# An SSM block with a quantised FFN: W_out centred over its outputs, the normalised rows kept, one addition a tile

## The chip, the core and the metric

One core of one Trainium2 chip runs the whole program. The time is that of one execution on the device, in microseconds (us); several executions are given by their median. TensorE multiplies matrices into PSUM, VectorE, ScalarE and GpSimd (POOL in the profile, VectorE is DVE, ScalarE is ACT) work on rows, SyncE (SP) issues most transfers. Each engine works through its own list of instructions in order and waits for semaphores that others raise.

## What is computed

x is 4 batches of 1024 tokens of 256 features, in fp32. The inner width is 512.

```python
xn = layernorm(x)                                   # each token
# state-space block on xn
xz = einsum('bsd,ed->bse', xn, W_in);  x_inner, z = split(xz, 2)
x_conv = silu(causal_conv4(x_inner) + conv_b)       # over tokens
s_C = second half of einsum('bsd,nd->bsn', x_conv, W_x)
h[t] = 0.95 * h[t-1] + x_conv[t]                    # scan over tokens
y = h * einsum('bsn,dn->bsd', s_C, exp(B_log)) * silu(z)
resid = xn + einsum('bsd,od->bso', y, W_out)
attn = (resid - mean(resid)) * rsqrt(var(resid) + 1e-5) * ln_g + ln_b
# ffn on xn: blocks of 32 scaled and rounded to a 6-bit grid
ffn = quantised(xn) @ quantised(weight).T + bias
out = x + attn + ffn
```

## The kernel before

A batch is 1024 tokens on 128 partitions: 8 tiles of 128 tokens by 256 features, in two halves of 4. `x_in` holds the rows of three batches (XS = 3), so batch 3 uses the place of batch 0. Matrix products are made in three passes with operands split into a high and a low part, which keeps fp32 accuracy.

The work is software pipelined by hand. In step s the engines treat batch s (`here`), finish batch s-1 (`prev`) and prepare batch s+1 (`nxt`). Steps -1, 0, 3 and 4 are written out, steps 1 and 2 are two turns of a loop on every engine (`Fori(1, LAST)` in `every_step`). In each step an engine runs its operations in the order that its function `step` lists, so a late operation holds up all behind it on that engine.

The part around the change:

- TensorE's `out_tile(b, t)` (L833) fills one PSUM bank (2 banks, used in turn): columns 256 to 511 with the FFN product and its bias (L843 is the first multiplication), columns 0 to 255 with the W_out product (L853 to L861). It may start when the tile two before it was taken (`obank_free`).
- VectorE's `take` (L1059) reads the bank twice: L1065 forms `rs` = xn + W_out product (xn made again as x * rstd1; the missing mean term is the same for the whole token and drops out of the second norm) with its row sum, L1068 forms `fx` = FFN product + x.
- ScalarE's `square` (L664) sums the squares around the mean, `moments` makes the mean and the variance, GpSimd's `rstd_2` (L437) the power -1/2 and `nmr2` = -mean * rstd. ScalarE's `norm_2` (L692) normalises, GpSimd's `scale_g` (L454) multiplies by ln_g, and VectorE's `finish` (L1072, L1081) adds `rs` into `fx`, in halves of a batch (128x1024). SP's `store` (L348) writes a half out, from `fx`. The last half is done in pairs of tiles (`rstd_2_pair`, `norm_2_pair`, `finish_pair`), shared by ScalarE and VectorE.
- `x_in` is only read. The load of batch 3 into the place of batch 0 (L359) waits until all tiles of batch 0 were taken.
- VectorE's step begins with `token_stats(nxt, 0)` (L932, L938), which waits for the rows of the next batch, and goes on with `conv_tap1(here, 2)`, `scan(here, 1)`, `conv_tap2(here, 3)`, `conv_tap1(here, 3)`, `take_tile(prev, 2)`, `take_tile(prev, 3)`. It ends with `scan(nxt, 0)`, `finish(prev, 1)`. TensorE's step has `out_tile(prev, 4)`, then `s_product(here)` (L808, L816), which waits for the four silu of `x_conv`.
- GpSimd's `gate(nxt, 0)` (L407, L411) multiplies the scan of channel block 0 by silu(z).
- In step -1 ScalarE makes `w_out_hi` (L576) and GpSimd `w_out_low` (L485) from the loaded W_out, which lies in `fx`.

Of the kernel before, what the change touches and what calls it, by code (L numbers as in the profile page):

```python
# [42 lines left out]
P = 128  # L43
# [18 lines left out]
def build(nc, x, w_in, conv_w, conv_b, w_x, b_log, w_out, ln_g, ln_b, ffn_w, ffn_b, out):  # L62
# [13 lines left out]
    with ExitStack() as ctx:  # L76
# [31 lines left out]
        x_in = sb("x_in", [P, XS, NT, DM])  # L108
# [4 lines left out]
        rstd1 = sb("rstd1", [P, XS, NT])  # L113
        nmr1 = sb("nmr1", [P, NT])
        rstd1_now = sb("rstd1_now", [P, NT])
        xn = sb("xn", [P, NT, DM])
# [18 lines left out]
        rs = sb("rs", [P, NT, DM])  # L135
        fx = sb("fx", [P, NT, DM])
        rsum = sb("rsum", [P, NT])
        nmu2 = sb("nmu2", [P, NT])
# [3 lines left out]
        nmr2 = sb("nmr2", [P, NT])  # L142
# [7 lines left out]
        w_in_f = rs[:, :, :].rearrange("p (k a) n -> p k (a n)", k=KM)  # L150
        w_out_f = fx[:, 0:4, :]
        w_ffn_nat = fx[:, 4:6, :]
        w_tmp = fx[:, 6:8, :]
# [26 lines left out]
        stored = [sem(f"stored{i}") for i in range(2)]  # L180
# [4 lines left out]
        w_in_lo_ready = sem("w_in_lo_ready")  # L185
        w_out_hi_ready = sem("w_out_hi_ready")
# [12 lines left out]
        w_ffn_hi_ready = sem("w_ffn_hi_ready")  # L199
        bias_ready = sem("bias_ready")  # L200
# [7 lines left out]
        rstd1_kept = sem("rstd1_kept")  # L208
# [35 lines left out]
        r_done = sem("r_done")  # L244
        obank_free = sem("obank_free")
        nmu2_ready = sem("nmu2_ready")
# [3 lines left out]
        nmr2_ready = sem("nmr2_ready")  # L250
        norm_ready = sem("norm_ready")
        scaled_ready = sem("scaled_ready")
        out_ready = sem("out_ready")
        pair_scaled = sem("pair_scaled")
        pair_done = sem("pair_done")
        pair_norm_act = sem("pair_norm_act")
        pair_norm_dve = sem("pair_norm_dve")
# [6 lines left out]
        PAIRS = [slice(NT - HT, NT - HT + 2), slice(NT - 2, NT)]  # L264

        def pair_count(i):
            return 2 * LAST + 2 + i
# [44 lines left out]
        def of_half(op):  # L312

            def run(b, g):
                if exists(b) and not (is_last(b) and g == 1):
                    op(b, g)
            return run
# [14 lines left out]
        def _(sp):  # L332
# [3 lines left out]
            for g in range(2):  # L336
                sp.dma_start(x_in[:, 0, tiles(g), :], x_tiles(0, g * HT, HT)).then_inc(in0_loaded[g], 16)
# [6 lines left out]
            for b in range(1, XS):  # L344
                sp.dma_start(x_in[:, b, :, :], x_tiles(b, 0, NT)).then_inc(x_loaded, 16)
                sp.wait_ge(x_loaded, 16 * b)

            def store(b, g):  # L348

                sp.wait_ge(out_ready, 2 * b + g + 1)  # L350
                sp.dma_start(out[b, half(g), :].rearrange("(t p) d -> p t d", p=P),
                             fx[:, tiles(g), :]).then_inc(stored[g], 16)


            for g in range(2):
                sp.nop().then_inc(stored[g], 16)

            sp.wait_ge(obank_free, 2 + NT)
            sp.dma_start(x_in[:, 0, :, :], x_tiles(XS, 0, NT)).then_inc(x_loaded, 16)  # L359
            with sp.Fori(0, LAST) as b:  # L360
                for g in range(2):
                    store(b, g)
            for i, pair in enumerate(PAIRS):
                if i == 1:
                    store(LAST, 0)
                sp.wait_ge(pair_done, i + 1)
                sp.dma_start(out[LAST, pair.start * P:pair.stop * P, :].rearrange("(t p) d -> p t d", p=P),
                             fx[:, pair, :]).then_inc(stored[1], 16)
            sp.wait_ge(stored[0], 16 * (NB + 1))
            sp.wait_ge(stored[1], 16 * (NB + 2))  # L370
# [3 lines left out]
        def _(pool):  # L374
# [8 lines left out]
            @of_batch  # L383
            def rstd_1(b, g):

                cols = tiles(g)
                n = 2 * b + g + 1
                wait(pool, ve1_ready, n)
                pool.tensor_tensor(rstd1_now[:, cols], ve1[:, cols], minus_half[:, cols], ALU.pow).then_inc(rstd1_ready, 1)
                wait(pool, rstd1_ready, n)  # L390

                wait(pool, xn_ready, NT * (b - 1) + HT * (g + 1))
                wait(pool, nm1_ready, n)
                pool.tensor_tensor(nmr1[:, cols], nm1[:, cols], rstd1_now[:, cols], ALU.mult).then_inc(nmr1_ready, 1)

                pool.tensor_copy(rstd1[:, b % XS, cols], rstd1_now[:, cols]).then_inc(rstd1_kept, 1)  # L396
# [39 lines left out]
            @of_half  # L436
            def rstd_2(b, g):  # L437
                cols = tiles(g)
                wait(pool, nmu2_ready, 2 * b + g + 1)
                wait(pool, ve2_ready, 2 * b + g + 1)  # L440
                pool.tensor_tensor(rstd2[:, cols], ve2[:, cols], minus_half[:, 0:HT], ALU.pow).then_inc(rstd2_ready, 1)
                wait(pool, rstd2_ready, 2 * b + g + 1)
                pool.tensor_tensor(nmr2[:, cols], nmu2[:, cols], rstd2[:, cols], ALU.mult).then_inc(nmr2_ready, 1)

            def rstd_2_pair(i):
                cols = PAIRS[i]
                pool.wait_ge(nmu2_ready, pair_count(i))
                pool.wait_ge(ve2_ready, pair_count(i))
                pool.tensor_tensor(rstd2[:, cols], ve2[:, cols], minus_half[:, 0:2], ALU.pow).then_inc(rstd2_ready, 1)
                pool.wait_ge(rstd2_ready, pair_count(i))  # L450
                pool.tensor_tensor(nmr2[:, cols], nmu2[:, cols], rstd2[:, cols], ALU.mult).then_inc(nmr2_ready, 1)

            @of_batch
            def scale_g(b, g):  # L454

                if not is_last(b):
                    scale_g_half(b, g)

            def scale_g_half(b, g):
                cols = tiles(g)  # L460
                wait(pool, norm_ready, NT * b + HT * (g + 1))
                pool.tensor_tensor(rs[:, cols, :], rs[:, cols, :],
                                   g_row[:, :].unsqueeze(1).broadcast_to([P, HT, DM]), ALU.mult).then_inc(scaled_ready, 1)
# [38 lines left out]
            def step(s):  # L502
# [9 lines left out]
                if first(nxt):  # L512
                    w_out_low()
                dequantise(here, 0)
# [15 lines left out]
            rstd_2_pair(0)  # L530
            scale_g_half(LAST, 0)
            rstd_2_pair(1)

        @block.scalar
        def _(act):
# [35 lines left out]
            def w_x_and_out_high():  # L571
# [3 lines left out]
                act.wait_ge(w_out_loaded, 16)  # L575
# [8 lines left out]
            def normalise(b, g):  # L584

                wait(act, nmr1_ready, 2 * b + g + 1)
                wait(act, rstd1_kept, 2 * b + g + 1)

                wait(act, tn_ready, 2 * (b - 1) + g + 1)
                wait(act, xq_ready, 2 * (b - 1) + g + 1)  # L590
                for t in range(g * HT, (g + 1) * HT):
                    act.activation(xn[:, t, :], x_in[:, b % XS, t, :], ACT.Identity, bias=nmr1[:, t:t + 1],  # L592
                                   scale=rstd1[:, b % XS, t:t + 1]).then_inc(xn_ready, 1)
# [63 lines left out]
            @of_half  # L657
            def squares(b, g):

                for t in range(g * HT, (g + 1) * HT):  # L660
                    square(b, t)
                moments(b, tiles(g))

            def square(b, t):  # L664

                wait(act, r_done, NT * b + t + 1)
                if t >= 2:
                    wait(act, sq_done, NT * b + t - 1)
                act.activation(sq_out[:, t % 2, :], rs[:, t, :], ACT.Square, bias=rsum[:, t:t + 1], scale=-float(DM),  # L669
                               accum_out=ssq[:, t:t + 1]).then_inc(sq_done, 1)  # L670

            def moments(b, cols):

                act.activation(nmu2[:, cols], rsum[:, cols], ACT.Copy, scale=-1.0 / DM).then_inc(nmu2_ready, 1)
                wait(act, sq_done, NT * b + cols.stop)
                act.activation(ve2[:, cols], ssq[:, cols], ACT.Copy, scale=1.0 / DM ** 3,
                               bias=LN_EPS).then_inc(ve2_ready, 1)

            def squares_pair(i):
                for t in range(PAIRS[i].start, PAIRS[i].stop):  # L680
                    square(LAST, t)
                moments(LAST, PAIRS[i])

            def norm_2_pair(i):

                t = PAIRS[i].start
# [550 lines left out]
```

## Time and profile before

| | us |
|---|---|
| median of 3 runs | 254.19 |
| lowest and highest | 252.54, 254.46 |
| profiled execution, first to last instruction | 252.2 |
| VectorE busy in it | 217.0 |
| TensorE busy in it | 212.0 |
| GpSimd, ScalarE busy in it | 178.2, 160.8 |

The profile is that of one execution. A row of a timeline gives start and duration of an instruction in us from the start of the span, its engine, line, operation, and in brackets the engine's idle time before it with what ended it. A row that begins with a stretch gives, for each engine, the busy time in it and the number of instructions. The granted clock of TensorE is a share of 2.4 GHz: 1.00 is that, 0.50 is 1.2 GHz.

### The profile page before, as it was taken

The numbers are of one execution on the slowest core, as the hardware profiler recorded it, in microseconds if no ns is written. First come the engines' busy times: TensorE is split into PE (matmuls) and PEld (weight loads), VectorE is DVE, ScalarE is ACT, GpSimd is POOL, SyncE is SP. The second block draws the span as 40 slices with busy tenths as digits, with TensorE's granted clock in tenths as the row PEclk, the third lists the DMA queues.
The fourth block names the chain that finished last, engine by engine and source line by source line (L and its number), as shares of the span: only waits on it lengthen the run. The fifth ranks groups of instructions, "written<-read, shape, count | busy, mean of one in ns | idle before, by whom it ended". The sixth has DMA issues, their size and how long they took to land.

```text
span 252.2 us, 3797 instructions
## 1 busy us (share of the span) xinstructions
PE 212.0 (84%) x1252; PEld 178.1 (71%) x1252; DVE 217.0 (86%) x335; ACT 160.8 (64%) x258; POOL 178.2 (71%) x127
## 2 busy tenths in 40 slices
PE   0347996397999999999999989989999999569960
PEld 0236884165789897898898968967989789469960
DVE  3998699959889998999999997999999779965355
ACT  2694893346893755948996379369974650853540
POOL 1539659991766699956895999677869995773162
PEclk9999999769999999999999999999999999958997
DMA  7975000000000000000801000002002000200204
GB/s 223 297 220 166 1 3 0 0 1 0 0 0 3 1 3 1 0 3 0 251 0 67 16 0 0 0 0 83 0 3 83 0 3 0 83 0 13 74 0 166
DMA packets 10773, 11.12 MB, mean 44 GB/s; under 512 B 648, under 2 KB 10120, under 8 KB 10760
## 3 DMA queue, kind: packets, MB, share of 16 engines
q1 hardware_dynamic: 9488, 9.96, 12.5%
q10 hardware_dynamic: 1272, 0.99, 1.5%
q8 instruction: 7, 0.11, 0.2%
q14 instruction: 6, 0.05, 0.1%
HBM read 6.76 MB, written 4.19 MB: 43 GB/s over the span
## 4 chain that ended last, share of the span: by engine, by line
PE 57%; DVE 22%; ACT 8%; issue 7%; POOL 2%; DMA 1%; POOLq 1%; DVEq 0%; ACTq 0%
PE slot L762 8%; PE slot L764 8%; PE slot L763 8%; DVE hy_rows L1030 5%; PE obank L853 5%; PE obank L854 5%; PE obank L861 5%; PE slot L816 4%; DVE hy_rows L1043 4%; DVE xc L1001 3%; PE slot L758 3%; PE obank L762 2%; PE obank L763 2%; PE obank L764 2%; DVE xn_lo L990 2%
## 5 line engine op out<-in xcount | busy, mean ns | idle before, releaser
L762 PE MATMUL slot<-xn_hi,w_in_lo 128*128 128x512 f32 x128 | 52.7, 411 | 4.0 <-DVE xn_lo L990 2.6
L763 PE MATMUL slot<-xn_lo,w_in_hi 128*128 128x512 f32 x128 | 51.4, 402 | 0.0
L764 PE MATMUL slot<-xn_hi,w_in_hi 128*128 128x512 f32 x128 | 51.3, 401 | 0.0
L411 POOL TENSOR_TENSOR hy_rows<-hy_rows,sz 128x1024 f32<-128x1024 f32 x16 | 33.8, 2111 | 22.6 <-DVE hy_rows L1030 22.6
L403 POOL TENSOR_TENSOR xc<-xc,tap 128x1021 f32<-128x1021 f32 x16 | 39.6, 2477 | 8.3 <-DVE xc L1001 8.0
L1001 DVE SCALAR_TENSOR_TENSOR xc<-slot,cw,xc 128x1023 f32<-128x1023 f32 (+1 forms) x32 | 40.3, 1259 | 3.7 <-ACT tap L629 3.5
L1030 DVE TENSOR_TENSOR_SCAN hy_rows<-decay,xc 128x1024 f32<-128x1024 f32 x16 | 41.8, 2610 | 1.5 <-ACT xc L641 1.5
L762 PEld LDWEIGHTS slot<-xn_hi,w_in_lo 128*128 128x128 f32 x128 | 24.7, 193 | 12.7 <-DVE xn_lo L990 3.5
L854 PE MATMUL obank<-w_out_hi,y_hi 128*128 128x256 f32 x128 | 32.7, 287 | 0.0
L853 PE MATMUL obank<-w_out_lo,y_hi 128*128 128x256 f32 x128 | 32.6, 287 | 0.0
L764 PEld LDWEIGHTS slot<-xn_hi,w_in_hi 128*128 128x128 f32 x128 | 24.6, 192 | 6.0
L763 PEld LDWEIGHTS slot<-xn_lo,w_in_hi 128*128 128x128 f32 x128 | 24.8, 194 | 5.1
L669 ACT ACTIVATE sq_out<-rs,rsum 128x256 bf16<-128x256 f32 x32 | 16.0, 504 | 16.8 <-DVE rs L1065 16.7
L1065 DVE SCALAR_TENSOR_TENSOR rs<-x_in,rstd,obank 128x256 f32<-128x256 f32 x32 | 14.8, 464 | 12.7 <-PE obank L861 12.6
L853 PEld LDWEIGHTS obank<-w_out_lo,y_hi 128*128 128x128 f32 x128 | 24.8, 194 | 0.0
L854 PEld LDWEIGHTS obank<-w_out_hi,y_hi 128*128 128x128 f32 x128 | 24.8, 193 | 0.0
L625 ACT ACTIVATE xc<-slot,cb,cw 128x1024 f32<-128x1024 f32 x16 | 19.3, 1206 | 7.3 <-PE slot L764 7.3
L420 POOL TENSOR_TENSOR y_lo<-hy_rows,y_hi 128x1024 fp32r<-128x1024 f32 x11 | 23.7, 2184 | 0.0
L655 ACT ACTIVATE y_hi<-hy_rows 128x1024 fp32r<-128x1024 f32 x16 | 16.2, 1053 | 11.2 <-PE obank L861 8.8
L1043 DVE TENSOR_TENSOR hy_rows<-slot,hy_rows 128x1024 f32<-128x1024 f32 x16 | 19.1, 1212 | 3.7 <-PE slot L828 3.7
L592 ACT ACTIVATE xn<-x_in,nmr,rstd 128x256 f32<-128x256 f32 (+1 forms) x32 | 16.5, 590 | 8.7 <-POOL rstd L396 6.0
L636 ACT ACTIVATE sz<-slot 128x1024 f32<-128x1024 f32 x16 | 16.3, 1018 | 8.5 <-PE slot L764 5.8
(105 smaller groups left out, 525.4 us busy)
## 6 DMA issues: line engine op xcount, KB each, us to landing
y<-fx SPq DMA_DIRECT2D x7, 512.0 KB, 2.9
x_in<-L_attn_x SPq DMA_DIRECT2D x3, 1024.0 KB, 6.0
x_in<-L_attn_x SPq DMA_DIRECT2D x2, 512.0 KB, 4.2
rs<-L_attn_W_in SPq DMA_DIRECT2D x2, 512.0 KB, 9.0
fx<-L_attn_W_out SPq DMA_DIRECT2D x1, 512.0 KB, 11.8
y<-fx SPq DMA_DIRECT2D x2, 256.0 KB, 2.1
fx<-L_ffn_weight ACTq DMA_DIRECT2D x1, 256.0 KB, 6.2
xc<-L_attn_B_log ACTq DMA_DIRECT2D x1, 256.0 KB
```

The source lines that it names most:

```text
L403: pool.tensor_tensor(xc[:, c, TAPS - 1:], xc[:, c, TAPS - 1:], tap0[:, c % 2, 0:n], ALU.add).then_inc(conv_ready, 1)
L411: pool.tensor_tensor(hy[:, c, :], hy[:, c, :], sz[:, :], ALU.mult).then_inc(hsz_ready, 1)
L420: pool.tensor_tensor(y_lo[:, c, :], hy[:, c, :], y_hi[:, c, :].bitcast(F32), ALU.subtract).then_inc(ylo_pool, 1)
L625: act.activation(xc[:, c, :], src, ACT.Identity, bias=cb[:, c:c + 1], scale=cw[:, c, TAPS - 1:TAPS]).then_inc(taps_ready, 1)
L762: pe.matmul(dst, w_lo, m_hi, start=first, stop=False)
L763: pe.matmul(dst, w_hi, m_lo, start=False, stop=False)
L764: return pe.matmul(dst, w_hi, m_hi, start=False, stop=last)
L853: pe.matmul(bank[:, 0:DM], y_hi[:, c, tok], w_out_lo[:, c, :], start=c == 0, stop=False)
L854: pe.matmul(bank[:, 0:DM], y_hi[:, c, tok], w_out_hi[:, c, :], start=False, stop=False)
L1001: dve.scalar_tensor_tensor(xc[:, c, back:], slot[SLOT_X[c]][:, 0:SEQ - back], cw[:, c, k:k + 1], xc[:, c, back:], ALU.mult, ALU.add).then_ ...
L1030: dve.tensor_tensor_scan(hy[:, c, :], decay[:, 0:1].broadcast_to([P, SEQ]), xc[:, c, :], 0.0, ALU.mult, ALU.add).then_inc(scan_done, 1)
L1043: dve.tensor_tensor(hy[:, c, :], slot[SLOT_CB[c]][:, :], hy[:, c, :], ALU.mult).then_inc(y_ready, 1)
```

## The change

1. W_out is centred: its sum over the 256 outputs is formed on VectorE, and GpSimd subtracts the mean (`centre_w_out`). As the mean over the features of xn is zero as well, that of xn + W_out product is zero, so neither row sum nor mean is needed.
2. xn of a batch is kept for as long as x (`rows` holds both for three batches). `take` is one 128x512 addition of the whole bank to xn and x, in place.
3. ScalarE squares and sums without a mean; `norm_2` and `nmr2` are gone. GpSimd multiplies the resid rows by ln_g as soon as they are squared, and `finish` is a multiply-add a tile (rows * rstd2 + x-row), four for a half, with the result in the rows of x.
4. SP stores from the rows of x. Batch 3 is loaded over batch 0 when both halves of batch 0 are stored.
5. The loop is written out. The last half goes through the same functions, in groups of 4, 2 and 2 tiles.
6. The scratch places of the weights move into `rows`. `w_out_high` comes later in step -1, `w_out_low` goes to step 0, behind the first dequantisation.

```diff
-        x_in = sb("x_in", [P, XS, NT, DM])
+        rows = sb("rows", [P, XS, 2, NT, DM])
...
-            with eng.Fori(1, LAST) as s:
+            for s in range(1, LAST):
                 step(s)
...
-            sp.wait_ge(obank_free, 2 + NT)
-            sp.dma_start(x_in[:, 0, :, :], x_tiles(XS, 0, NT)).then_inc(x_loaded, 16)
-            with sp.Fori(0, LAST) as b:
-                for g in range(2):
-                    store(b, g)
...
+            for b in range(NB):
+                for i in range(len(groups(b))):
+                    store(b, i)
+                if b == 0:
+                    sp.wait_ge(stored, 32)
+                    sp.dma_start(x_of(XS), x_tiles(XS, 0, NT)).then_inc(x_loaded, 16)
...
+            def rstd_2(b, i):
+                cols = groups(b)[i]
+                n = cols.stop - cols.start
+                wait(pool, ve2_ready, group_count(b, i))
+
+                wait(pool, out_ready, 2 * (b - 1) + min(i, 1) + 1)
+                pool.tensor_tensor(rstd2[:, cols], ve2[:, cols], minus_half[:, 0:n], ALU.pow).then_inc(rstd2_ready, 1)
...
+            def scale_g(b, i):
+                cols = groups(b)[i]
+                n = cols.stop - cols.start
+
+                wait(pool, sq_done, NT * b + cols.stop)
+                pool.tensor_tensor(xn_of(b)[:, cols, :], xn_of(b)[:, cols, :],
+                                   g_row[:, :].unsqueeze(1).broadcast_to([P, n, DM]), ALU.mult).then_inc(scaled_ready, 1)
...
+            def centre_w_out():
+
+                pool.wait_ge(w_out_summed, 1)
+                chain(pool.tensor_scalar(w_out_sum[:, :], w_out_sum[:, :], -1.0 / DM, None, ALU.mult))
+                pool.tensor_tensor(w_out_f, w_out_f, w_out_sum[:, :].unsqueeze(2).broadcast_to([P, NCH, DM]),
+                                   ALU.add).then_inc(w_out_centred, 1)
...
                 if first(nxt):
                     prepare_b()
                     prepare_bias()
-                if first(nxt):
+                    centre_w_out()
+                dequantise(here, 0)
+                if first(here):
                     w_out_low()
-                dequantise(here, 0)
...
+            def squares(b, i):
+
+                cols = groups(b)[i]
+                for t in range(cols.start, cols.stop):
+                    wait(act, taken, NT * b + t + 1)
+                    if t >= 2:
+                        wait(act, sq_done, NT * b + t - 1)
+                    act.activation(sq_out[:, t % 2, :], xn_of(b)[:, t, :], ACT.Square,
+                                   accum_out=ssq[:, t:t + 1]).then_inc(sq_done, 1)
...
-                norm_2(prev, 1)
...
-                norm_2(here, 0)
...
-                dve.scalar_tensor_tensor(rs[:, t, :], x_in[:, b % XS, t, :], rstd1[:, b % XS, t:t + 1],
-                                         obank[t % 2][:, 0:DM], ALU.mult, ALU.add,
-                                         accum_out=rsum[:, t:t + 1]).then_inc(r_done, 1)
-                dve.tensor_tensor(fx[:, t, :], obank[t % 2][:, DM:2 * DM], x_in[:, b % XS, t, :],
-                                  ALU.add).then_inc(obank_free, 1)
...
+                both = rows[:, b % XS, :, t, :]
+                dve.tensor_tensor(both, obank[t % 2][:, :].rearrange("p (h d) -> p h d", h=2), both,
+                                  ALU.add).then_inc(taken, 1)
...
-                dve.tensor_tensor(fx[:, cols, :], fx[:, cols, :], rs[:, cols, :], ALU.add).then_inc(out_ready, 1)
...
+                for t in range(cols.start, cols.stop):
+                    ins = dve.scalar_tensor_tensor(x_of(b)[:, t, :], xn_of(b)[:, t, :], rstd2[:, t:t + 1],
+                                                   x_of(b)[:, t, :], ALU.mult, ALU.add)
+                ins.then_inc(out_ready, 1)
```

## Rows read from the trace of the kernel before

**Rows 1.** The page, busy us (share of the span) and instructions of each engine:
```profile
PE 212.0 (84%) x1252; PEld 178.1 (71%) x1252; DVE 217.0 (86%) x335; ACT 160.8 (64%) x258; POOL 178.2 (71%) x127
```
**Rows 2.** Busy time by stretch, steps 1 and 2; then clock, DMA share, GB/s:
```profile
83.80:136.30 52.50, 52.50 (x324) 44.92 (x324) 50.72 (x80) 39.60 (x64) 43.00 (x28) 1.00 0.10 31
136.30:189.00 52.70, 50.38 (x313) 42.58 (x312) 50.89 (x79) 37.57 (x61) 43.01 (x28) 1.00 0.06 20
```
**Rows 3.** Timeline of VectorE, from step 1 into step 2 (start, duration, line):
```profile
135.18 1.19 DVE L1081 TENSOR_TENSOR fx<-fx,rs 128x1024 f32<-128x1024 f32 x1
136.30 1.39 DVE L938 BATCH_NORM_STATS2 bn<-x_in 128x6 f32 x4
...
143.81 0.47 DVE L1065 SCALAR_TENSOR_TENSOR rs<-x_in,rstd,obank 128x256 f32<-128x256 f32 x1
...
144.21 0.41 DVE L1068 TENSOR_TENSOR fx<-obank,x_in 128x256 f32<-128x256 f32 x1
144.54 0.30 DVE L953 TENSOR_SCALAR nm<-mv 128x4 f32<-128x4 f32 x1
```
**Rows 4.** Timeline of TensorE in step 2, output tile 4 and `s_product`:
```profile
144.87 0.28 PE L843 MATMUL obank<-bias_rows,ones_r 128*128 128x256 f32 x1
...
148.13 1.92 PE L816 MATMUL slot<-xc,w_x_t 128*32 128x512 f32 x16 [0.85 <-ACT xc L641]
```
**Rows 5.** SP's transfers: issue of L359, then sizes and us from issue to landing, then L345's:
```profile
119.14 0.37 SPq L359 DMA_DIRECT2D x_in<-L_attn_x  x1
...
x_in<-L_attn_x SPq DMA_DIRECT2D x1, 1024.0 KB, 6.0
...
y<-fx SPq DMA_DIRECT2D x7, 512.0 KB, 2.9
...
DMA to landing us min/median/max: 5.4/10.1/14.8
```
**Rows 6.** TensorE's restart in step 0 (timeline), then busy time and clock by stretch:
```profile
48.49 3.64 PE L816 MATMUL slot<-xc,w_x_t 128*32 128x512 f32 x16 [5.25 <-issue]
...
48.00:50.00 2.00, 1.51 (x8) 0.46 (x12) 2.00 (x4) 1.31 (x2) 2.00 (x1) 0.50 0.00 0
...
54.00:56.00 2.00, 2.00 (x10) 1.62 (x9) 2.00 (x2) 1.18 (x3) 2.00 (x3) 0.94 0.00 0
```
**Rows 7.** Groups of instructions by line and shape (busy us, mean ns, idle before):
```profile
L1114 DVE TENSOR_TENSOR w_ffn_lo<-obank,w_ffn_hi 128x512 fp32r<-128x512 f32 x1 | 0.7, 681 | 0.0
...
L481 POOL TENSOR_TENSOR b_t<-xc 128x512 fp32r<-128x512 f32 x1 | 1.3, 1267 | 1.5 <-ACT xc L569 1.5
...
L485 POOL TENSOR_TENSOR w_out_lo<-fx,w_out_hi 128x1024 fp32r<-128x1024 f32 x1 | 2.4, 2417 | 0.0
```
**Rows 8.** Timelines of VectorE and GpSimd, where both have two SBUF inputs:
```profile
15.07 0.69 DVE L1109 SCALAR_TENSOR_TENSOR fx<-fx,hy_rows 128x512 f32<-128x512 f32 x1
15.79 1.63 DVE L1110 TENSOR_TENSOR fx<-fx,hy_rows 128x512 f32<-128x512 f32 x1
...
15.37 1.52 POOL L477 TENSOR_TENSOR xc<-xc,b_t 128x512 f32<-128x512 f32 x1 [4.85 <-ACT b_t L561]
...
135.34 2.90 POOL L411 TENSOR_TENSOR hy_rows<-hy_rows,sz 128x1024 f32<-128x1024 f32 x1 [2.23 <-DVE hy_rows L1030]
```
**Rows 9.** Idle time in steps -1 and 0 (timelines), then GpSimd's waits in all:
```profile
27.43 2.60 DVE L1001 SCALAR_TENSOR_TENSOR xc<-slot,cw,xc 128x1023 f32<-128x1023 f32 x2 [2.79 <-ACT tap L629]
...
30.11 2.00 POOL L403 TENSOR_TENSOR xc<-xc,tap 128x1021 f32<-128x1021 f32 x1 [1.96 <-DVE xc L1001]
...
POOL hy_rows L411 <- DVE hy_rows L1030: 22.6, 8, 5.6
```
**Rows 10.** The chain that ended last, its end (start, us, what):
```profile
246.10 1.32 POOLq L76
...
247.45 0.61 ACT rs L688
...
248.88 0.69 DVE fx L1199
```

More of the change, by code:

```diff
@@ L179, in build @@
         row_loaded = [sem(f"row_loaded{i}") for i in range(3)]
-        stored = [sem(f"stored{i}") for i in range(2)]
+        stored = sem("stored")
         ident_ready = sem("ident_ready")
@@ L344, in _, with store @@
             for b in range(1, XS):
-                sp.dma_start(x_in[:, b, :, :], x_tiles(b, 0, NT)).then_inc(x_loaded, 16)
+                sp.dma_start(x_of(b), x_tiles(b, 0, NT)).then_inc(x_loaded, 16)
                 sp.wait_ge(x_loaded, 16 * b)
[L348 to L352, printed above, removed]
-            for g in range(2):
-                sp.nop().then_inc(stored[g], 16)
-            sp.wait_ge(obank_free, 2 + NT)
-            sp.dma_start(x_in[:, 0, :, :], x_tiles(XS, 0, NT)).then_inc(x_loaded, 16)
-            with sp.Fori(0, LAST) as b:
-                for g in range(2):
-                    store(b, g)
[L363 to L370, printed above, removed]
+            def store(b, i):
+                cols = groups(b)[i]
+                sp.wait_ge(out_ready, group_count(b, i))
+                sp.dma_start(out[b, cols.start * P:cols.stop * P, :].rearrange("(t p) d -> p t d", p=P),
+                             x_of(b)[:, cols, :]).then_inc(stored, 16)
+            for b in range(NB):
[4 more added lines that the diff above has]
+                    sp.dma_start(x_of(XS), x_tiles(XS, 0, NT)).then_inc(x_loaded, 16)
+            sp.wait_ge(stored, 16 * (2 * NB + 1))
         @block.gpsimd
@@ L675, in moments @@
                 wait(act, sq_done, NT * b + cols.stop)
-                act.activation(ve2[:, cols], ssq[:, cols], ACT.Copy, scale=1.0 / DM ** 3,
+                wait(act, rstd2_ready, 2 * (b - 1) + min(i, 1) + 1)
+                act.activation(ve2[:, cols], ssq[:, cols], ACT.Copy, scale=1.0 / DM,
                                bias=LN_EPS).then_inc(ve2_ready, 1)
[L679 to L682, printed above, removed]
@@ L684, in norm_2_pair @@
-            def norm_2_pair(i):
-                t = PAIRS[i].start
-                act.wait_ge(nmr2_ready, pair_count(i))
-                act.activation(rs[:, t, :], rs[:, t, :], ACT.Identity, bias=nmr2[:, t:t + 1],
-                               scale=rstd2[:, t:t + 1]).then_inc(pair_norm_act, 1)
-            @of_half
-            def norm_2(b, g):
-                wait(act, nmr2_ready, 2 * b + g + 1)
-                for t in range(g * HT, (g + 1) * HT):
-                    act.activation(rs[:, t, :], rs[:, t, :], ACT.Identity, bias=nmr2[:, t:t + 1],
-                                   scale=rstd2[:, t:t + 1]).then_inc(norm_ready, 1)
@@ L733, in step @@
                 silu_x(nxt, 2)
+                if first(nxt):
+                    w_out_high()
                 silu_x(nxt, 3)
@@ L838, in out_tile @@
                         pe.wait_ge(bias_ready, 1)
-                wait(pe, obank_free, NT * b + t + 1)
+                        pe.wait_ge(w_ffn_lo_ready, 1)
+                wait(pe, taken, NT * b + t - 1)
                 tok = slice(t * P, (t + 1) * P)
@@ L1170, in step @@
                 block_max(nxt, 1)
+                if first(nxt):
+                    w_out_sums()
                 conv_tap2(nxt, 0)
```

175 lines of the change are left out of this document (55 added, 120 removed).

## The prediction

> **What bounds the kernel now.** I read the page's busy shares first, then the busy time by stretch, then the timelines of VectorE and TensorE where step 1 hands over to step 2, and last the rows of the transfers, the clock and the end. TensorE and VectorE are both near 85% of the span [rows 1], so the shares name no bound; the stretches do. In step 1 (83.80 to 136.30) TensorE is busy for all of its 52.50 us: it alone is the bound there. In step 2 (136.30 to 189.00) it is busy for 50.38 of 52.70, so 2.32 us are idle [rows 2], and VectorE at 50.89 is as full. An edit that only relieves VectorE, ScalarE or GpSimd can therefore win at most 2.3 us in step 2, nothing in step 1, and something in the tail. A new wait of VectorE, on the other hand, has little to hide behind.
>
> How little is seen where step 2 begins. VectorE ends `finish(0, 1)` (L1081) at 136.37, starts `token_stats(3, 0)` at once (136.30, the rows overlap), and 8.3 us later `take_tile(1, 2)` ends (144.21 + 0.41 = 144.62) [rows 3]. TensorE starts output tile 4 of batch 1, which needs that tile's bank, at 144.87 [rows 4]. The slack is 0.25 us.
>
> **The change part by part.**
>
> *The reload of batch 3.* Before, the rows of `x_in` for batch 0 were free once the last tile was taken, so the load for batch 3 was issued at 119.14 [rows 5], 17 us ahead of `token_stats(3, 0)`. After, the result of batch 0 is built in those rows. SP loads batch 3 only when both halves of batch 0 have been stored, and the second half is finished by `finish(0, 1)`, the very instruction ahead of `token_stats(3, 0)` on VectorE. So VectorE stands still for a store of 512 KB and then a load of 1 MB, one behind the other. The store takes 2.9 us in the median. The load took 6.0 at 119.14, with a store queued behind it, and 5.4 at best on L345 [rows 5]; I take 5.4, as the new load is alone. With 0.1 (my allowance) for the hand-overs the stall is 8.4 us, at most 9.0. Behind the waiting `token_stats` stand the convolution, the scans and the takes of step 2; ScalarE, GpSimd and then TensorE wait for these.
>
> *When `finish(0, 1)` ends.* It was one 128x1024 addition of 1.19 us. Now it is four fused multiply-adds of 128x256. No row has one of that size out of SBUF; half of the 128x512 one (0.69) is 0.35, the one with PSUM and an accumulator takes 0.47 [rows 3, 8], so the four cost 1.4 to 1.9; I take 1.5. The two takes ahead of it become one 128x512 addition out of PSUM each. The nearest row, L1114, lasts 0.68 and the next instruction starts 0.60 after it [rows 7]; the pair it replaces takes from 143.81 to 144.54, 0.73 [rows 3]. That is 0.13 a tile, 4 us of VectorE over 32 tiles, which is worth nothing where TensorE is the bound. So the four begin at 135.18 - 0.26 = 134.9 and end at 136.4.
>
> That holds if nothing comes between them. In the preparation GpSimd's L477 is ready at 15.37, while VectorE's L1109 runs (to 15.76); the next VectorE instruction, L1110, starts at 15.79 and takes 1.63 instead of the 0.69 of L1109: it waits until GpSimd's ends at 16.89 [rows 8]. So an instruction with two SBUF inputs on VectorE and one on GpSimd exclude each other, and the one that waited goes first. The single L1081 gave no gap; four instructions give three. GpSimd's `gate(2, 0)` becomes ready just as `finish(0, 1)` starts: it begins at 135.34 and takes 2.90, of which 1.03 is L1081's rest [rows 3, 8]. So 1.9 us of it can fall between the first and the second multiply-add. The bounds are 0 and 1.9; I take 1.9, since that row is the nearest, and `finish(0, 1)` ends at 138.3. (The Trainium skill, SBUF — State Buffer, section "Who interferes with whom", says that a VectorE instruction with two SBUF inputs and a GpSimd one that reads SBUF exclude each other for the whole instruction, whichever starts first. Rows 8 agree, and this rule speaks against cutting one instruction into four; by it the sum is the first one below, without it the second.)
>
> *What the stall costs.* `token_stats(3, 0)` starts at 138.3 + 8.4 = 146.7 instead of 136.30, 10.4 late (8.5 if nothing cuts in). Less the slack of 0.25 and the 0.13 of the take, TensorE starts output tile 4 some 10.0 us late (8.1), having been idle that long. The one comparable gap before is 5.25 us ahead of L816 at 48.49. After it the granted clock was 0.50 (the 1.2 GHz level) until about 54.2: 5.7 us at half speed, 2.85 lost [rows 6]. The same loss follows here. Of it 0.85 is hidden, since the `s_product` behind that tile waited 0.85 anyway [rows 4]. So 2.0 comes on top: TensorE is 12.0 us late at `s_product` (10.1).
>
> *What is won back in step 2.* At most TensorE's remaining idle time, 2.32 - 0.85 = 1.5 [rows 2, 4]. GpSimd no longer forms `nmr2` and ScalarE no longer runs `norm_2`, so both are early. But `finish(1, 0)` is also four instructions beside a busy GpSimd. I take 0.9 back with cuts, 1.5 without, bounds 0 and 1.5.
>
> *The other finishes.* `finish(1, 1)` meets `gate(3, 0)` in the same way, and no reload follows: up to 1.9 later on VectorE, some 0.5 of it slack (an estimate: TensorE's and ScalarE's work ahead), so +1.4, bounds 0 and 1.9. Without cuts it is 0.
>
> *W_out centred.* A sum on VectorE, a small and a 128x1024 operation on GpSimd, and two operations moved later. Each lies in an idle stretch: VectorE waits 2.79 us for the first tap, GpSimd 1.96 for the first convolution and 5.6 at longest for a scan [rows 9], and the removed 128x1024 `w_out_low` gives its place to the new one. Cost 0; if a cover fails, that is one GpSimd operation of up to 2.42 us (as `w_out_low`, L485 [rows 7]) less its cover of 1.96, 0.5. TensorE's multiplications are as many as before.
>
> *Steps written out.* At the loop's turn VectorE goes from L1081 into L938 with no gap [rows 3]: 0.
>
> *The tail.* From the square of the last tile the chain ran GpSimd's power, then `nmr2` (1.32), ScalarE's normalisation from 247.45 on, and two VectorE instructions, to 248.88 + 0.69 = 249.57 [rows 10]. After: the power as before, then GpSimd scales 128x512 (1.27 as L481 [rows 7]) in place of the 1.32, then two multiply-adds (0.75 at 0.35 and 0.40) in place of the 2.12 from 247.45 to 249.57. The take ends 0.27 later, as its whole 0.68 has to pass instead of 0.41. Net: -0.05 - 1.37 + 0.27 = -1.2.
>
> **The sum.** Profiled span 252.2. With cuts: 252.2 + 12.0 - 0.9 + 1.4 - 1.2 = 263.5. The median of the runs (254.19) is 2.0 above this span, and the fastest run 0.3 above it; I add the 2.0: 265.5.
>
> **The rivals.**
> - *The stall alone, no cuts:* VectorE's four instructions follow each other too closely for GpSimd. 252.2 + 10.1 - 1.5 - 1.2 = 259.6, so 261.6 in the median. For it: rows 8 show a wait between L1109 and L1110, and the four have none. Against: GpSimd's request is older.
> - *Cuts at every finish:* behind `finish(1, 0)` GpSimd has a dequantisation and three subtractions ready, each of about 2 us, and one goes between each pair. Three cuts of 1.9 delay `y_product(2, 3)`, for which TensorE waits: 265.5 + 4.5 = 270.
> - *Faster:* the stall is covered. If the load landed by 136.4, VectorE would go on as before, and what is left is the gains: 252.2 - 1.5 - 1.2 = 249.5, 251.5 in the median. It decides if store and load together take under about 3 us. For it: TensorE has 8.6 us of work in hand at 136.3. Against: VectorE's 8.3 us of work after `token_stats` uses all of that, and store and load show 2.9 and 5.4.
> - *No change:* the reload is not seen because another engine was the true limit of step 2, and the gains balance the rest; 254. Nothing in rows 2 to 4 speaks for it.
>
> **How the numbers follow.** With cuts 0.50, the stall alone 0.30, cuts at every finish 0.08, faster 0.07, no change 0.05. The range goes from the stall alone with its shortest terms (261.6, less the clock's 2.0 and with an offset of 0.3 instead of 2.0: some 257.5) to every cut (270), and leaves out the faster and the unchanged case and little else. Slower by over 1% (about what a measurement of this kernel tells from no change) takes the first three cases, 0.88; same 0.05; faster 0.07.
>
> **What would show it.** In the changed kernel's trace: `token_stats` of batch 3 waiting for the transfer into the rows' buffer for 8 us or more (right), or starting without a wait (wrong). Between the multiply-adds of `finish(0, 1)` one that takes about 2.3 us (cut) or four of 0.3 to 0.5 (no cut). TensorE idle for 8 to 10 us ahead of output tile 4 of batch 1, then a stretch at clock 0.50. At the end one GpSimd operation between the power and the last two VectorE instructions. The prediction falls if TensorE's idle time there is under 3 us.

## The result and the profile after

The changed kernel is slower: 263.84 us in the median (262.98 to 265.18, 4 runs) against 253.83 (252.54 to 254.46, 4 runs), a ratio of 1.040 (95% interval 1.035 to 1.044). The profiled execution lasted 261.1 us, where that of before lasted 252.2. Of the version below that has both the reload undone and the gate waiting, four of eleven executions, the profiled one among them, took 257.7 us or more at a lower clock; its median and ratio are those of the other seven.

The page's busy times of the changed kernel answer to [rows 1]:

```profile
PE 214.1 (82%) x1252; PEld 180.1 (69%) x1252; DVE 214.6 (82%) x291; ACT 142.7 (55%) x219; POOL 178.7 (68%) x114
```

VectorE is busy for 2.4 us less and ScalarE for 18, and the kernel lasts 8.9 us longer: the loss is waiting. Where it lies is seen by stretch (length; busy us and instructions of PE, PEld, DVE, ACT, POOL; clock, DMA share, GB/s), which answers to [rows 2]:

```profile
84.00:134.50 50.50, 50.49 (x316) 43.30 (x315) 46.81 (x63) 33.09 (x52) 41.24 (x23) 1.00 0.04 12
134.50:146.00 11.50, 10.42 (x64) 8.94 (x62) 3.40 (x5) 4.03 (x7) 2.15 (x1) 1.00 0.41 137
146.00:160.00 14.00, 5.67 (x27) 4.53 (x31) 13.85 (x32) 4.03 (x8) 11.26 (x5) 0.64 0.00 0
160.00:199.00 39.00, 38.99 (x237) 33.11 (x230) 35.74 (x36) 26.99 (x38) 30.14 (x19) 1.00 0.04 14
```

Before 134.5 and behind 160 TensorE is full. Between them VectorE works 3.40 of 11.50 us while the DMA engines move data, and then TensorE works 5.67 of 14.00, at a clock of 0.64 in the mean. VectorE's timeline gives the cause (start, duration, line, and in brackets the idle time before), as [rows 3] do for before:

```profile
134.51 3.38 DVE L1021 SCALAR_TENSOR_TENSOR rows<-rows,rstd 128x256 f32<-128x256 f32 x4
146.07 1.41 DVE L891 BATCH_NORM_STATS2 bn<-rows 128x6 f32<-128x256 f32 x4 [8.18 <-DMA rows<-L_attn_x]
153.59 0.68 DVE L1011 TENSOR_TENSOR rows<-obank,rows 128x512 f32<-128x512 f32 x1
...
176.63 1.67 DVE L1021 SCALAR_TENSOR_TENSOR rows<-rows,rstd 128x256 f32<-128x256 f32 x4
...
196.71 3.39 DVE L1021 SCALAR_TENSOR_TENSOR rows<-rows,rstd 128x256 f32<-128x256 f32 x4
```

`finish(0, 1)` ends at 137.9; `token_stats(3, 0)` waits 8.18 us for its rows and starts 9.77 later than before. The chain that ended last names the two transfers that lie between (start, us, what):

```profile
137.93 2.97 DMA y<-rows
140.91 5.14 DMA rows<-L_attn_x
```

TensorE's timeline answers to [rows 4]. Output tile 4 of batch 1 (L796) starts at 154.33 instead of 144.87:

```profile
154.33 0.58 PE L796 MATMUL obank<-bias_rows,ones_r 128*128 128x256 f32 x1 [9.41 <-DVE rows L1011]
...
158.68 2.57 PE L768 MATMUL slot<-xc,w_x_t 128*32 128x512 f32 x16
...
210.43 1.92 PE L768 MATMUL slot<-xc,w_x_t 128*32 128x512 f32 x16 [1.03 <-ACT xc L621]
```

By stretches of 2 us the granted clock was 0.50 up to 160 (the 1.2 GHz level), as it was behind the gap of [rows 6]:

```profile
158.00:160.00 2.00, 2.00 (x12) 0.85 (x15) 2.00 (x5) 0.88 (x1) 2.00 (x1) 0.50 0.00 0
160.00:162.00 2.00, 2.00 (x18) 0.94 (x11) 1.20 (x2) 0.67 (x1) 1.92 (x3) 0.99 0.00 0
```

The second mark of the change is in VectorE's timeline too: the four multiply-adds take 1.67 us where nothing comes between (`finish(1, 0)`, at 176.63) and 3.38 or 3.39 where something does (`finish(0, 1)` and `finish(1, 1)`, the first and the last row). GpSimd's timeline has what came into the first, `gate(2, 0)`:

```profile
134.67 2.15 POOL L390 TENSOR_TENSOR hy_rows<-hy_rows,sz 128x1024 f32<-128x1024 f32 x1 [2.23 <-DVE hy_rows L983]
```

### The profile page after: what moved, and what is told of

Its sections match the earlier page's. It is cut to its first block, busy times and chain, and to the rows that moved or that the text cites. A ratio compares the mean times of both kernels' runs of the same rounds, so it can differ in the third digit from the quotient of the medians.

```text
span 261.1 us, 3429 instructions
## 1 busy us (share of the span) xinstructions
PE 214.1 (82%) x1252; PEld 180.1 (69%) x1252; DVE 214.6 (82%) x291; ACT 142.7 (55%) x219; POOL 178.7 (68%) x114
## 4 chain that ended last, share of the span: by engine, by line
PE 35%; DVE 23%; issue 16%; POOL 14%; ACT 6%; DMA 5%; POOLq 0%; DVEq 0%; ACTq 0%
DVE xc L954 8%; DVE hy_rows L983 6%; PE slot L714 5%; PE slot L716 4%; PE slot L715 4%; POOL rows L430 4%; PE slot L710 4%; DMA rows<-L_attn_x 3%; PE slot L768 3%; POOL xc L382 3%; PE obank L807 2%; PE obank L814 2%; PE obank L806 2%; POOL hy_rows L390 2%; POOL rstd L422 2%
## 5 line engine op out<-in xcount | busy, mean ns | idle before, releaser
L390 POOL TENSOR_TENSOR hy_rows<-hy_rows,sz 128x1024 f32<-128x1024 f32 x16 | 33.1, 2067 | 19.5 <-DVE hy_rows L983 19.5
L983 DVE TENSOR_TENSOR_SCAN hy_rows<-decay,xc 128x1024 f32<-128x1024 f32 x16 | 38.8, 2427 | 1.8 <-ACT xc L621 1.8
L645 ACT ACTIVATE sq_out<-rows 128x256 bf16<-128x256 f32 x32 | 13.1, 414 | 41.2 <-DVE rows L1011 41.1
L807 PE MATMUL obank<-w_out_hi,y_hi 128*128 128x256 f32 x128 | 33.4, 291 | 0.0
L806 PE MATMUL obank<-w_out_lo,y_hi 128*128 128x256 f32 x128 | 33.3, 289 | 0.0
L1011 DVE TENSOR_TENSOR rows<-obank,rows 128x512 f32<-128x512 f32 x32 | 21.6, 678 | 11.3 <-PE obank L814 11.1
L399 POOL TENSOR_TENSOR y_lo<-hy_rows,y_hi 128x1024 fp32r<-128x1024 f32 x11 | 22.7, 2091 | 0.0
L430 POOL TENSOR_TENSOR rows<-rows,g_rows 128x1024 f32<-128x1024 f32 (+1 forms) x9 | 22.3, 2483 | 0.0
L422 POOL TENSOR_TENSOR rstd<-ve,minus_half 128x4 f32<-128x4 f32 (+1 forms) x9 | 12.6, 1398 | 13.0 <-ACT ve L650 13.0
```

The lines of the kernel that those rows point to most:

```text
L390: pool.tensor_tensor(hy[:, c, :], hy[:, c, :], sz[:, :], ALU.mult).then_inc(hsz_ready, 1)
L399: pool.tensor_tensor(y_lo[:, c, :], hy[:, c, :], y_hi[:, c, :].bitcast(F32), ALU.subtract).then_inc(ylo_pool, 1)
L430: pool.tensor_tensor(xn_of(b)[:, cols, :], xn_of(b)[:, cols, :], g_row[:, :].unsqueeze(1).broadcast_to([P, n, DM]), ALU.mult).then_inc(sca ...
L806: pe.matmul(bank[:, 0:DM], y_hi[:, c, tok], w_out_lo[:, c, :], start=c == 0, stop=False)
L807: pe.matmul(bank[:, 0:DM], y_hi[:, c, tok], w_out_hi[:, c, :], start=False, stop=False)
L983: dve.tensor_tensor_scan(hy[:, c, :], decay[:, 0:1].broadcast_to([P, SEQ]), xc[:, c, :], 0.0, ALU.mult, ALU.add).then_inc(scan_done, 1)
```

## The experiments

The theory was that two things cost time: the reload of batch 3, which stands behind a store and `finish(0, 1)`, and the multiply-adds of `finish`, between which GpSimd's instructions fall. The rivals were that one of the two alone makes the loss, and that the written-out loop or another engine does. Ratios are to the kernel before on the same chip, with 95% intervals.

**The reload undone.** `finish` writes over the rows of xn, the store reads there, and each half of batch 3 is loaded as soon as that half of batch 0 is finished, with no store between. (ScalarE's normalisation of batch 3, which writes the rows of xn, waits for the stores instead.)

```diff
-                    ins = dve.scalar_tensor_tensor(x_of(b)[:, t, :], xn_of(b)[:, t, :], rstd2[:, t:t + 1],
+                    ins = dve.scalar_tensor_tensor(xn_of(b)[:, t, :], xn_of(b)[:, t, :], rstd2[:, t:t + 1],
...
-                if b == 0:
-                    sp.wait_ge(stored, 32)
-                    sp.dma_start(x_of(XS), x_tiles(XS, 0, NT)).then_inc(x_loaded, 16)
+                    if b == 0:
+                        sp.dma_start(x_of(XS)[:, tiles(i), :], x_tiles(XS, i * HT, HT)).then_inc(in3_loaded[i], 16)
```

> The changed kernel, but finish writes its result over the kept xn rows instead of the x rows, the stores read there, and batch 3 is loaded over the x rows of batch 0 in two halves, each as soon as the finish of that half is done (not stored). token_stats(3, 0) then needs only the first half, which is free some 20 us earlier. Theory (the wait for store and load is the loss): no wait before token_stats of batch 3, TensorE's idle 9.41 us ahead of output tile 4 of batch 1 and the slow clock behind it are gone, 9.5 + 1.7 = 11.2 us less: span about 250, median about 252 (ratio to before 0.985 to 0.998). Rival 1 (the four multiply-adds, cut by GpSimd, are the loss): stays above 260. Rival 2 (the written-out steps are the loss): stays above 260.

Measured: 258.07 us (257.37 to 259.35), ratio 1.016 (1.010 to 1.021). The stall is gone: `token_stats(3, 0)` follows `finish(0, 1)` directly, and TensorE waits 1.13 us ahead of output tile 4 instead of 9.41. But the kernel is still slower than before, where 252 was expected. VectorE's timeline shows why:

```profile
168.88 5.06 DVE L1024 SCALAR_TENSOR_TENSOR rows<-rows,rstd 128x256 f32<-128x256 f32 x4
```

GpSimd's:

```profile
169.36 2.16 POOL L412 TENSOR_TENSOR xd<-xq,s 128x1024 f32<-128x1024 fp8e4 x1
171.48 6.28 POOL L399 TENSOR_TENSOR y_lo<-hy_rows,y_hi 128x1024 fp32r<-128x1024 f32 x3
```

and TensorE's, the line that waits for `y_product(2, 3)` (L999) behind that finish:

```profile
175.13 1.09 PE L711 MATMUL slot<-ident,xd 128*128 128x128 f32 x8 [2.97 <-DVE hy_rows L999]
```

Now `finish(1, 0)` is cut twice (5.06 instead of 1.67), by the dequantisation and the first of three subtractions, and TensorE waits 2.97 us, with a clock of 0.56 to 0.59 behind it, by stretches of 2 us from 176 to 180. In the changed kernel the same `finish(1, 0)` was whole.

**The reload alone, in the kernel before.** SP loads batch 3 only after both halves of batch 0 are stored; all else is the kernel before.

```diff
-            sp.wait_ge(obank_free, 2 + NT)
+            for g in range(2):
+                store(0, g)
+            for g in range(2):
+                sp.wait_ge(stored[g], 32)
             sp.dma_start(x_in[:, 0, :, :], x_tiles(XS, 0, NT)).then_inc(x_loaded, 16)
-            with sp.Fori(0, LAST) as b:
+            for b in range(1, LAST):
```

> The kernel before with one edit: SP issues the load of batch 3 only after both halves of batch 0 have been stored, as the changed kernel does; SP's two loop turns are written out for it. Theory: token_stats(3, 0) waits about 8 us (store 2.9 and load 5.1 behind the end of finish(0, 1)), TensorE idles about 8 us ahead of output tile 4 of batch 1 and runs about 5.7 us at clock 0.50 behind it: 254 + 9 to 10 = 263 to 264, ratio 1.035 to 1.04. Rival 1 (only the changed VectorE and GpSimd work makes the wait cost): below 258. Rival 2 (hidden): 254.

Measured: 261.2 us (259.48 to 263.3), ratio 1.031 (1.025 to 1.037), a little under what was expected. VectorE's timeline and TensorE's:

```profile
143.44 1.41 DVE L941 BATCH_NORM_STATS2 bn<-x_in 128x6 f32 x4 [8.47 <-DMA x_in<-L_attn_x]
```

```profile
151.83 0.58 PE L846 MATMUL obank<-bias_rows,ones_r 128*128 128x256 f32 x1 [8.20 <-DVE fx L1071]
```

So the order of SP's transfers makes most of the loss by itself, with the layer norm and W_out as they were. The rival that no stall would be seen falls.

**The loop alone.** The kernel before with its turns written out.

```diff
-            with eng.Fori(1, LAST) as s:
+            for s in range(1, LAST):
```

> The kernel before with its loops written out and nothing else. Theory: no change, 253.5 to 254.5 (ratio 0.997 to 1.003), as VectorE goes from one turn to the next without a gap. Rival (the instructions that are now fetched, or the registers and branches that fall away, matter): more than 0.5% either way.

Measured: 253.85 us (12 runs), ratio 0.998 (0.995 to 1.001). No cost or gain of writing the steps out is seen.

**The cut of one finish taken away.** In the changed kernel `gate` of channel block 0 waits until the finish ahead of it is over.

```diff
                 wait(pool, sz_ready, NCH * b + c + 1)
+                if c == 0:
+                    wait(pool, out_ready, 2 * (b - 2) + 2)
```

> The changed kernel, with one wait more: GpSimd's gate of channel block 0 waits until finish(prev, 1) has ended, so it can't come between the four multiply-adds. The reload stays as it is. Theory (the cut delays the store, and so the wait, by about 1.8 us, and costs about 1 us in step 3): finish(0, 1) takes 1.6 instead of 3.4 us, token_stats(3, 0) starts 1.8 us earlier, 264 - 2 to 3 = 261 to 262 (ratio to before 1.028 to 1.034). Rival (the cut is hidden, or the later gate costs as much): 263.5 to 264.5.

Measured: 261.38 us (6 runs), ratio 1.030 (1.025 to 1.035), as expected. VectorE's timeline:

```profile
135.17 1.64 DVE L1023 SCALAR_TENSOR_TENSOR rows<-rows,rstd 128x256 f32<-128x256 f32 x4
145.03 1.41 DVE L893 BATCH_NORM_STATS2 bn<-rows 128x6 f32<-128x256 f32 x4 [8.22 <-DMA rows<-L_attn_x]
```

The finish is whole (1.64), the wait for the transfer is the same (8.22) and starts earlier, and TensorE is idle for 7.70 instead of 9.41 us. So the cuts at `gate` make about one point of the ratio. With the same wait added to the version without the reload's stall:

> The run that reloads by halves, with the one wait more that keeps the gate of channel block 0 behind finish(prev, 1). Theory: takes the cuts out of finish(0, 1) and finish(1, 1) alone, 1.8 us each on VectorE, of which the later gate gives some back; finish(1, 0) is still cut twice: 258.1 - 2 to 3 = 255 to 256. Rival (cuts cost nothing without the reload): 258.

Measured: 254.39 us (7 runs), ratio 1.004 (1.000 to 1.008). The expected 255 to 256 us was meant against a kernel before at 254.71, a ratio of 1.001 to 1.005. In the profiled execution `finish(1, 0)`, which that wait does not cover, still lasted 5.06 us, and TensorE stood idle for 2.99 us behind it. That this is also what is left in the seven runs is not shown.

**The finish earlier.** `finish(prev, 1)` goes ahead of `scan(nxt, 0)`, so the store and the reload start earlier and the scan covers a part of them.

```diff
-                scan(nxt, 0)
                 finish(prev, 1)
+                scan(nxt, 0)
```

> The changed kernel, with finish(prev, 1) ahead of scan(nxt, 0) on VectorE instead of behind it. No gate is ready then, and the stores start earlier by the scan and the cut. Theory: the wait of token_stats(3, 0) falls from 8.2 to about 4.5 us (the scan, 2.3 to 3.3, lies in it, and the transfers start 4 to 5 us earlier), TensorE's idle time to about 5: 264 - 5 = 259, ratio 1.015 to 1.025, somewhat above where the clock still falls. Rival (only a wait that is gone as a whole helps): 262 to 264.

Measured: 258.02 us (4 runs), ratio 1.018 (1.013 to 1.024): the time is as expected, the wait is not. VectorE's timeline:

```profile
131.13 2.60 DVE L1021 SCALAR_TENSOR_TENSOR rows<-rows,rstd 128x256 f32<-128x256 f32 x4
133.65 2.28 DVE L983 TENSOR_TENSOR_SCAN hy_rows<-decay,xc 128x1024 f32<-128x1024 f32 x1
...
142.25 1.41 DVE L891 BATCH_NORM_STATS2 bn<-rows 128x6 f32<-128x256 f32 x4 [6.32 <-DMA rows<-L_attn_x]
```

The wait falls from 8.18 to 6.32 us, where some 4.5 was expected: the scan now lasts 2.28, not 3.29, so it covers less. `token_stats` starts 3.8 us earlier and TensorE's idle time falls from 9.41 to 5.75. The edit also shortens `finish(0, 1)`, which lasts 2.60 us here (an earlier GpSimd instruction ends in it, and the gate comes later), so the gain is not that of the cover alone.

**The waiting instruction later.** `token_stats(nxt, 0)` and what belongs to it go behind `scan(here, 2)`, so that VectorE has work while the rows come.

```diff
-                token_stats(nxt, 0)
...
-                aggregate(nxt, 0)
...
+                take_tile(prev, 3)
+                scan(here, 2)
+                token_stats(nxt, 0)
+                aggregate(nxt, 0)
+                token_stats(nxt, 1)
```

> The changed kernel, where VectorE's step takes token_stats of the next batch, its aggregation and mean_var behind scan(here, 2), some 9.5 us of work later; stores and the reload as changed. Theory (the loss is that VectorE waits with work of its own behind the wait): the 8.2 us are covered, at most 1 us of waiting is left, TensorE's idle 9.41 us and the slow clock are gone, the cuts stay: as the run that reloads by halves, 258 (256.5 to 259.5). Rival (the transfers themselves disturb, or the statistics come too late for GpSimd and ScalarE): above 260.

Measured: 266.93 us (4 runs), ratio 1.053 (1.047 to 1.058), 9 us above what was expected. VectorE no longer waits for the transfer, so the stall is gone here too; yet this is the slowest of all. VectorE's timeline:

```profile
174.15 8.62 DVE L1021 SCALAR_TENSOR_TENSOR rows<-rows,rstd 128x256 f32<-128x256 f32 x4
```

and GpSimd's:

```profile
174.17 1.91 POOL L412 TENSOR_TENSOR xd<-xq,s 128x1024 f32<-128x1024 fp8e4 x1
176.04 6.46 POOL L399 TENSOR_TENSOR y_lo<-hy_rows,y_hi 128x1024 fp32r<-128x1024 f32 x3
```

The two engines take turns, an instruction of GpSimd's of about 2 us against a multiply-add of 0.4, until `finish(1, 0)` has lasted 8.62 us; TensorE is idle 6.56 us behind it. `finish(0, 0)` is cut as well (5.06). Not all of the loss is of that kind. The first `s_product`, ahead of every finish, starts at 51.63, behind an idle time of 6.77 us; in all other versions it starts at 48.1 to 50.0, behind 5.2. So the later statistics cost some 2 to 3 us by themselves, and the rival that they come too late is right in part. From the `s_product` of batch 1 to that of batch 3 this version takes 114.9 us where the one with neither loss (below) takes 100.6 and the one with the reload alone 110.0. The two cut finishes, with TensorE idle for 2.98 and 6.56 us behind them, so cost more in these stretches than the stall does. Why GpSimd arrives just then was not tried apart.

**Neither loss.** The version with the reload undone, and `finish` as one addition of 128x1024: ScalarE multiplies by rstd2 in the places where `norm_2` stood, GpSimd by ln_g behind it. The last two pairs keep the multiply-adds.

```diff
+            def norm_2(b, i):
...
+                    act.activation(xn_of(b)[:, t, :], xn_of(b)[:, t, :], ACT.Copy,
+                                   scale=rstd2[:, t:t + 1]).then_inc(norm_ready, 1)
...
+                if one_addition(b, i):
+                    dve.tensor_tensor(xn_of(b)[:, cols, :], xn_of(b)[:, cols, :], x_of(b)[:, cols, :],
+                                      ALU.add).then_inc(out_ready, 1)
+                    return
```

> The run that reloads by halves (result over the xn rows), and in it the finish of every half but the last two pairs as before the change: ScalarE multiplies by rstd2 (four instructions, between the power and ln_g), GpSimd multiplies by ln_g, VectorE adds once, 128x1024. Theory (the rest of the loss, 258.1 against 254.7, is GpSimd coming between the multiply-adds: 1.8 us in finish(0, 1) and finish(1, 1), 3.4 in finish(1, 0)): finish takes 1.2 each, with at most one wait; TensorE's idle 2.97 us ahead of t_deq(2, 1) shrinks below 1; 258 - 4.7 = 253.4, ratio 0.99 to 1.0. Rival (the rest lies in the one addition a tile, or in the centring): stays at 257 to 258.5.

Measured: 250.3 us (249.14 to 251.23, 6 runs), ratio 0.987 (0.983 to 0.991): faster than both kernels, and 3 us better than expected. The line of the addition, by source (least, middle, longest ns):

```profile
L1046 DVE TENSOR_TENSOR rows<-rows x7: 1193/1216/1527, 114.1 to 238.7; 128x1024 f32<-128x1024 f32 x7
```

No finish of a half is longer than 1.53 us. The rest of the change is therefore a gain, which the changed kernel hides behind two losses; the rival that the rest of the loss lies in the one addition a tile or in the centring falls. How the gain divides among the centred W_out, the one addition a tile and the shorter tail was not tried apart. One part is seen in the rows: `finish(1, 0)` takes 1.21 us here, where in the kernel before GpSimd held it up to 2.90.

**The stall alone, and whether the losses add up.** The same edit to `finish`, with the reload as in the changed kernel.

> The changed kernel with the reload as it is, but with the last norm's multiplication on ScalarE and one addition of 128x1024 for a half, so that nothing can come between. It fills the fourth place of a table: reload and multiply-adds (the changed kernel, 1.040 times the kernel before), multiply-adds alone (1.016), neither (0.987), and here the reload alone. If the two losses simply add up, the multiply-adds cost 2.9% here as well, and the ratio is 1.011 (256.5 us). If they overlap, since GpSimd falls behind during the wait for the reload and finds fewer gaps, the reload costs more by itself: the half of batch 0 is finished near 135.2, VectorE then waits some 8.2 us for the rows, TensorE is idle for 7 to 8 us ahead of output tile 4 of batch 1 and loses up to 1.8 more at clock 0.50. By the second, 8 to 9.5 us above the kernel with neither: a ratio of 1.020 to 1.025 (258.5 to 260 us). If the reload were harmless, 0.987.

Measured: 259.72 us (258.53 to 261.37, 4 runs), ratio 1.024 (1.016 to 1.031), as expected for losses that overlap. VectorE's timeline, then TensorE's:

```profile
135.69 1.19 DVE L1043 TENSOR_TENSOR rows<-rows 128x1024 f32<-128x1024 f32 x1
145.52 1.41 DVE L913 BATCH_NORM_STATS2 bn<-rows 128x6 f32<-128x256 f32 x4 [8.63 <-DMA rows<-L_attn_x]
```

```profile
153.76 0.58 PE L818 MATMUL obank<-bias_rows,ones_r 128*128 128x256 f32 x1 [7.62 <-DVE rows L1033]
```

The losses do not simply add up. Beside the version with neither (0.987), the reload alone costs 3.7 points, the multiply-adds alone 2.9, both together 5.3. That is 1.3 points less than the sum, little more than the four intervals together leave open (1.1, the root of the sum of the squared half-widths), so the ratios alone hardly settle it. Where they overlap is seen from the starts of TensorE's `s_product` of batches 1, 2 and 3 in one execution of each (us from one to the next, then to the end):

| | 1 to 2 | 2 to 3 | 3 to the end |
|---|---|---|---|
| before | 50.89 | 52.11 | 51.96 |
| neither loss | 50.35 | 50.24 | 49.92 |
| multiply-adds alone | 52.75 | 55.07 | 50.77 |
| reload alone | 59.61 | 50.34 | 49.44 |
| changed kernel | 61.56 | 51.75 | 50.67 |

The kernel before with its loop written out has 50.70, 52.03 and 51.37, so by that pair two executions differ by 0.2, 0.1 and 0.6 us in these columns without a cause. The multiply-adds cost some 2 us in the first stretch with or without the reload. In the second they cost 4.8 us without it and 1.4 with it. GpSimd's timeline of the changed kernel shows what differs:

```profile
177.49 0.46 POOL L409 TENSOR_TENSOR held_pool<-minus_half 128x1 f32<-128x1 f32 x1 [3.37 <-PE slot L710]
177.91 2.16 POOL L412 TENSOR_TENSOR xd<-xq,s 128x1024 f32<-128x1024 fp8e4 x1
```

GpSimd waits 3.37 us for TensorE, which the stall had made late and which has not been idle since 154.33, and its dequantisation starts 1.3 us into `finish(1, 0)` (176.63), too late to come between. Without the stall it waits 2.15 us and starts 0.5 us into it. No run moves GpSimd alone, so this reason is read from the rows.

## Why the prediction was right, and which terms were off

The forecast of 265.5 us with its range of 257.5 to 270.0 holds the 263.84, and the case named the likeliest is the one that came: a stall, with a cut of `finish(0, 1)`. The closeness is in part luck: the span was put 2.4 us too high and the way from span to median 0.7 too low. Step by step, in us of the profiled execution (late against before):

| step of the prediction | predicted | measured |
|---|---|---|
| `finish(0, 1)` ends | 138.3 | 137.9 |
| VectorE waits for store and load | 8.4 | 8.18 |
| `token_stats(3, 0)` late | 10.4 | 9.77 |
| output tile 4 late | 10.0 | 9.46 |
| slow clock on top | 2.0 | 1.7 |
| `s_product` of batch 2 late at its end | 12.0 | 11.2 |
| won back in step 2, less the cut of `finish(1, 1)` | -0.9 + 1.4 = +0.5 | -1.0 |
| tail (measured: from there to the end) | -1.2 | -1.3 |
| end | 263.5 | 261.1 |

- *The reload.* Right in mechanism and size; the store took 2.97 and the load 5.14. The reload alone in the kernel before (ratio 1.031) and its undoing (TensorE's wait from 9.41 to 1.13) show it as the cause.
- *The cut of `finish(0, 1)`.* Right: 3.38 instead of 1.67, with `gate(2, 0)` inside it, and whole once the gate waits. The cut was put at 1.9 and was 1.7; the four themselves were put at 1.5 and took 1.67. The Trainium skill, SBUF — State Buffer, section "Who interferes with whom", has two such instructions exclude each other for the whole instruction, whichever starts first; the rows agree, and the 8.62 us of the version with late statistics shows what it makes of four in a row.
- *"I take 0.9 back with cuts"* and *"`finish(1, 1)` meets `gate(3, 0)` [...] so +1.4"*: this step missed. The cut came (3.39), but TensorE waited only 1.03 us ahead of `s_product` of batch 3, and `finish(1, 0)`, counted as partly cut, was whole. From `s_product` 2 to 3 the kernel won 1.0 us net, where 0.5 was to be lost. These 1.5 us are most of the 2.4 by which the sum was high. What the prediction overlooked is that in the kernel before the single addition of `finish(1, 0)` was itself held up by GpSimd, and TensorE with it (GpSimd's, VectorE's and TensorE's timelines of the kernel before):

```profile
166.45 1.91 POOL L433 TENSOR_TENSOR xd<-xq,s 128x1024 f32<-128x1024 fp8e4 x1
166.54 2.90 DVE L1081 TENSOR_TENSOR fx<-fx,rs 128x1024 f32<-128x1024 f32 x1
170.63 1.09 PE L758 MATMUL slot<-ident,xd 128*128 128x128 f32 x8 [0.82 <-DVE hy_rows L1043]
```

The stall takes this away: with the reload alone in the kernel before, the same addition lasts 1.21 us, TensorE does not wait there, and from `s_product` 2 to 3 it takes 50.41 us instead of 52.11.
- *The slow clock* cost 1.7 and not 2.0: the stretch at 0.50 after an idle time of 9.41 us ended near 160, 5.7 us behind TensorE's restart at 154.33, about as long as after the 5.25 us of [rows 6]. But at 0.50 the 128x256 multiplications followed each other every 0.21 us (from 154.71 on), and at 1.00 every 0.12 (from 161.41 on), a factor of 1.8 and not of 2: 5.7 us lose 2.5 and not 2.85, and less the hidden 0.85 that is 1.7.
- *W_out centred and steps written out at nothing.* The loop alone gave 0.998. The centring was not run alone; up to `s_product` of batch 1 the changed kernel is 0.1 us early (97.12 against 97.24). Kernels that should not differ up to there reach it up to 1.5 us apart (95.70 in the kernel before with its loop written out), so this leaves room for the 0.5 that was named, but not for an uncovered operation of 2.4.
- *The tail.* The chain's end answers to [rows 10]:

```profile
255.67 0.73 POOLq L76
256.40 1.24 POOL rows L430
257.65 0.02 issue
257.67 0.48 DVE rows L1021
```

One GpSimd operation of 1.24 stands where `nmr2` stood, and the normalisation on ScalarE is gone. From the end of TensorE's last multiplication to that of VectorE's last instruction it takes 4.79 us (253.76 to 258.55) instead of 5.98 (243.59 to 249.57), 1.2 less, as forecast. A term is missing in that sum all the same: the last take starts 0.4 us late, behind a `finish` of 2.10 us that GpSimd held up.
- *From span to median.* 2.0 was added; the median lies 2.7 above the profiled span, as the profiled execution (262.98) was the fastest of the four.
- *The rivals.* "The stall alone" is nearest to what the reload with one addition shows: 259.72 us, where 261.6 was given for it. "Cuts at every finish" did not come in the changed kernel, as GpSimd had to wait for a late TensorE; it came where the stall was taken away. "Faster" was named as what remains if the stall is covered, 251.5; covering the stall alone gave 258.07, because the cuts then grew. Only with both gone was it 250.3.

## What to carry to other kernels

When a result is put into the buffer of an input, follow the next load into that buffer back to what must end before it, and see which instruction waits for the load and what is queued behind that: here a store and a load, 8.2 us, in front of a whole step. Several short two-input instructions in a row on VectorE leave room for GpSimd's long ones between them, so four multiply-adds can cost far more than the instruction that they replace; one long addition, with the multiplication on a less busy engine, can be held up once only: it lasted 2.90 us where that happened in the kernel before, and 1.2 to 1.5 elsewhere. And losses that share an engine need not add up: taking away the larger can bring out the smaller (4.8 us instead of 1.4 in one step here), so run the version without either.

## What the runs showed of the hardware beyond what was expected

- GpSimd's instructions can come between back-to-back instructions of VectorE each time, not once: four multiply-adds of 128x256 lasted 1.67, 3.38, 5.06 or 8.62 us, with none, one, two or four of GpSimd's instructions in front of them or between them: some 1.7 us for each. Where only the end of one fell into them, they lasted 1.92, 2.10 or 2.60.
- A multiply-add of 128x256 out of SBUF lasts 0.48 us in the middle, where half of the 128x512 one of [rows 8] would be 0.35; back to back the four start some 0.4 us apart (1.67 for four).
- Two executions of kernels that differ by nothing measurable (before, and before with its loop written out) had spans of 252.2 and 249.8 us, so a profiled span by itself is no measure of a 1% effect.
